# The last pair of expert rows added on TensorE with identity matmuls, and the fifth pair's sum moved ahead of the last product on VectorE

## The edit

Four products with the identity as the stationary operand add the four rows of each token of the last pair (`zpair[7]`, 512 columns each) to the second bank of the last shared product, ahead of its addition to `xres`. VectorE waits for them before it adds that bank, and no longer runs `sum_pair` for pair 7. `sum_pair` for pair 4 stands one place earlier, ahead of the last `shared_hidden`. The store of the last pair waits for the bank's addition in place of the pair's sum.

```diff
+        pair_added = sem("pair_added")
...
             if t == AHEAD_OF_SHARED:
                 eng.wait_ge(sd_out, 2 * (B - 1) + 1)
+            elif t == PAIRS - 1:
+                eng.wait_ge(sd_out, 2 * B)
             else:
                 eng.wait_ge(z_sum, t + 1)
...
             for k in range(down, SH_STEPS):
                 shared_down(k)
 
+            pe.wait_ge(ld_z[PAIRS - 1], 32)
+            for j in range(TOPK):
+                mm = pe.matmul(o_bank[1][:, :], ident[:, :], zpair[PAIRS - 1][:, :, j, :], start=False, stop=j == TOPK - 1,
+                               skip_group_check=True)
+            mm.then_inc(pair_added, 1)
...
                 for i in range(2):
+                    if b == B - 1 and i:
+                        dve.wait_ge(pair_added, 1)
                     r = xres[:, b * QT + 2 * i:b * QT + 2 * i + 2, :]
...
             sum_pair(dve, link, 3)
+            sum_pair(dve, link, 4)
             shared_hidden(SH_UPS + 3)
-            sum_pair(dve, link, 4)
             sum_pair(dve, link, 5)
             sum_pair(dve, link, AHEAD_OF_SHARED)
             dve.wait_ge(z_sum, AHEAD_OF_SHARED + 1)
             shared_sum(B - 1)
-            sum_pair(dve, link, 7)
```

## What the kernel has to compute

```python
logits = flat @ router_w.T + router_bias              # 32 experts
scores = softmax(logits)
topk_scores, topk_idx = top_k(scores, 4)              # then normed to sum 1
h = silu(flat @ gate_w[e].T) * (flat @ up_w[e].T)     # for each expert e
sel = (h @ down_w[e].T) of the 4 experts chosen
out = (sel * topk_scores).sum(axis=1)
out = out + (silu(flat @ sgate_w.T) * (flat @ sup_w.T)) @ sdown_w.T   # the shared expert
return x + out
```

## Baseline

| | us |
|---|---|
| median of 3 runs | 584.33 |
| lowest and highest | 582.68, 586.7 |
| the profiled execution's own time | 587.87 |
| its span in the profile | 586.1 |
| TensorE busy in the span | 518.6 (88%) |
| VectorE busy in the span | 386.0 (66%) |
| last product's end to last VectorE operation's end, in the span | 573.9 to 583.5 |

### Profiler output for the unedited kernel

The page is one execution under the profiler, slowest core; times in us unless marked ns, Lnnn a source line. Parts: engine busy times, 40 slices in busy tenths (PEclk is TensorE's granted clock), DMA queues, the critical chain, the costliest instruction groups (busy, mean ns, idle before and its releaser), DMA issues.

```text
span 586.1 us, 11246 instructions
## 1 busy us (share of the span) xinstructions
PE 518.6 (88%) x2811; PEld 300.6 (51%) x2812; DVE 386.0 (66%) x1231; ACT 310.3 (53%) x642; POOL 273.4 (47%) x370
## 2 busy tenths in 40 slices
PE   3376999998999888989998898989999999999991
PEld 2132223333343233323423555539999999999661
DVE  3567697668968778888774237335666666666278
ACT  2211666675665655646567212126777777778210
POOL 5712650260813372503352047725777778777300
PEclk9767999999999898988999999998999999999996
DMA  6466284036500169101101995874655556555495
GB/s 195 140 204 192 71 198 91 29 93 164 114 2 29 55 198 247 60 1 39 57 13 47 375 433 195 274 223 131 178 171 174 172 167 177 171 174 157 184 371 217
DMA packets 60104, 90.57 MB, mean 155 GB/s; under 512 B 8262, under 2 KB 50854, under 8 KB 59558
## 3 DMA queue, kind: packets, MB, share of 16 engines
q1 hardware_dynamic: 47862, 64.72, 36.8%
q0 software_dynamic: 7680, 21.37, 10.2%
q10 hardware_dynamic: 4528, 4.07, 2.1%
HBM read 55.56 MB, written 34.28 MB: 153 GB/s over the span
## 4 chain that ended last, share of the span: by engine, by line
PE 62%; DVE 15%; DMA 8%; SPq 7%; issue 5%; ACT 2%; POOL 1%; ACTq 0%; DVEq 0%
PE m_bank L794 15%; PE o_bank L701 7%; PE m_bank L687 6%; PE s_bank L675 6%; PE misc L615 4%; DVE mx L1287 4%; PE s_bank L804 4%; PE s_bank L784 4%; PE misc L804 4%; SPq L509 3%; DMA weights<-mturn 3%; PE s_bank L737 2%; PE m_bank L737 2%; SPq L447 2%; PE misc L638 2%
## 5 line engine op out<-in xcount | busy, mean ns | idle before, releaser
L1287 DVE TENSOR_REDUCE mx<-m_bank 128x1 f32<-128x512 f32 x256 | 163.7, 680 | 59.7 <-PE m_bank L687 58.8
L903 ACT ACTIVATE weights<-s_bank 128x512 f32<-128x512 f32 x256 | 141.3, 605 | 99.6 <-PE s_bank L675 99.2
L687 PE MATMUL m_bank<-weights 96*128 96x512 bf16 x256 | 103.4, 409 | 27.7 <-DVE mx L1287 14.6
L1116 POOL DMA_INDIRECT choice_rows<-late,dest_k x96 | 94.1, 980 | 33.5 <-POOL dest_k L1108 22.5
L675 PE MATMUL s_bank<-weights 99*128 99x512 bf16 x256 | 98.8, 393 | 7.6 <-DMA weights<-mturn 5.8
L794 PE MATMUL m_bank<-late,early 128*128 128x128 f32 x768 | 103.0, 278 | 0.1
L794 PEld LDWEIGHTS m_bank<-late,early 128*128 128x128 f32 x768 | 94.9, 194 | 0.4 <-ACT early L934 0.3
L1077 POOL DMA_INDIRECT slot_rows<-xrow,slot_i x64 | 62.4, 975 | 47.5 <-DVEq L1278 27.9
L701 PE MATMUL o_bank<-weights 128*32 128x512 f32 x512 | 71.2, 629 | 0.0
L687 PEld LDWEIGHTS m_bank<-weights 96*128 96x128 bf16 x256 | 29.2, 115 | 77.5 <-DVE mx L1287 47.5
L675 PEld LDWEIGHTS s_bank<-weights 99*128 99x128 bf16 x256 | 26.0, 102 | 68.2 <-ACT weights L903 31.2
(11 more groups left out here) (169 smaller groups left out, 751.9 us busy)
## 6 DMA issues: line engine op xcount, KB each, us to landing
late<-slot_rows SPq DMA_DIRECT2D x96, 134.0 KB
weights<-in_wall SPq DMA_DIRECT2D x4, 3072.0 KB, 21.5
weights<-parts SPq DMA_DIRECT2D x36, 256.0 KB, 5.4
weights<-choice_rows SPq DMA_DIRECT2D x16, 512.0 KB, 5.4
parts<-early SPq DMA_DIRECT2D x16, 384.0 KB, 2.5
slot_rows<-zeros SPq DMA_DIRECT2D x33, 134.0 KB, 3.0
weights<-parts SPq DMA_DIRECT2D x18, 128.0 KB, 2.6
early<-in_ctxT SPq DMA_DIRECT2D x4, 512.0 KB, 5.1
```

Source lines behind the costliest of these rows:

```text
L687: pe.matmul(m_bank[n % M_BANKS][:, :], qs[b % 2][0:SHIFT_ROW, h, t:T:QT], ks[b % 2][0:SHIFT_ROW, h, :], start=True, stop=True).then_inc(m_ ...
L903: act.activation(expo[s % P_RING], s_bank[s % S_BANKS][:, :], ACT.Exp, scale=SCALE).then_inc(exp_done, 1)
L1116: pool.indirect_dma_start(choice_rows, bass.IndirectOffsetOnAxis(ap=dest_k[r][:, 0:1], axis=0), yo[:, r, :], None).then_inc(z_out[r], 16)
L1287: dve.tensor_reduce(mx[:, g % 2, t * GH + j:t * GH + j + 1], m_bank[n % M_BANKS][:, :], AX.X, ALU.max, negate=True).then_inc(m_done, 1)
```

## Measured

Run time went up by 0.62%.

| | before | after |
|---|---|---|
| median, us (22 runs each) | 584.49 | 588.36 |
| lowest and highest, us | 580.35, 587.02 | 581.8, 591.67 |
| the profiled execution's own time, us | 587.87 | 589.38 |
| its span, us | 586.1 | 587.5 |

The ratio of the runs is 1.0062, with a 95% interval from 1.0039 to 1.0085: the change makes the kernel slower by 2.3 to 5.0 us. The ratio leaves out three of the 22 executions after the change (590.58 to 591.67 us) as slow, over 1.5% above the fastest; the median without them is 587.99 us. The forecast was 0.3% slower; the median lies 1.0 us above its range.

A forecast was written before the change was run, and what follows sets the result against it. TensorE's products behind the last rows were to bound the end: landing 577.3 to 578.0, products 6.8 us, bank 0.7 us, so 1.3 to 2.0 us later than before, hiding VectorE's 5.2 us gain. Forecast 586.0 us, range 582.6 to 587.4.

The forecast's parts named there:

- VectorE's chain loses two sums: At the end on VectorE: pair seven's sum goes (2.7 us), pair four's moves into a gap (about 2.6 us more).
- TensorE waits for the last rows, and the clock falls in the wait: Behind the last shared product: TensorE idles from 573.9 to 577.3 or 578.0 us, the granted clock by then at 0.50.
- The rows land at 577.3 to 578.0: Pair seven's last load: issued at 571.9, median landing 5.4 us, so 577.3; bytes still move between 577 and 578 us.
- The store's price: One store that now falls earlier shares the queues with the last load: 0.7 us at most at 385 GB/s.
- The four products take 6.8 us at the low clock: TensorE's new products after the landing: 6.8 us, as two of 512 columns took 3.38 us at that clock.
- The sum: At the kernel's end: products end at 584.1 to 584.8, bank's addition (0.7 us) at 584.8 to 585.5, against 583.47 before.

## Review

### Why the prediction was right on the direction and too small in size

The main cause of the measured outcome: the change moves the last pair's addition from VectorE to TensorE, and there it stands as wait, products and bank addition in a row behind the landing of the last rows. In the trace after, the rows land at 578.78 us, the products run from 578.82 to 584.20 and the bank is added by 584.93: 6.2 us behind the landing. Before, VectorE added the pair in 2.7 us (580.80 to 583.47), at its own place in the queue, 2.9 us after the landing at 577.9. When the four products read rows that had landed long before, which leaves the last pair out of the result, the kernel went from 1.0062 to 0.9925 of the time before, and the stretch from the last gate to the end of VectorE's work from 15.8 to 9.8 us (13.0 before). With the products alone, the fifth pair's sum in its old place, the ratio was 1.0068: the loss is theirs.

Step by step:

- VectorE's chain loses two sums, about 5.2 us. Right that this is hidden, but the gain was put too high. After the change VectorE was ready for the second bank at 578.39, 9.2 us behind the last gate; before, it began that bank 9.7 us behind it (580.21). The sum of the fifth pair (`zpair[4]`) overran its gap by 0.8 us, VectorE waited 1.09 us for the rows of `zpair[6]`, and then it idled 5.84 us for the products. With products that need not wait, the stretch from the last gate to VectorE's end was 3.2 us shorter than before, not 5.2 (one profile). The move of the fifth sum alone shortened it by 2.6 us, as predicted, though its timed ratio, 0.9997 (0.9963 to 1.0031), does not resolve that.
- TensorE waits for the last rows, and the clock falls in the wait. Right. The granted clock was 0.50 when the products began. The Trainium skill's page "TensorE: Matmul & The Clock Gate" (Loop structure matters more than you think) says that a long DMA wait between products lets TensorE fall back to its lower clock; the trace agrees, with 1.00 at 574 us and 0.50 at 576 in a gap of 5.5 us.
- The rows land at 577.3 to 578.0. This is the step that failed, by its size. Put on the clock of the profile before, where the last gate stands 1.32 us later, the products began at 578.82 + 1.32 = 580.1 us, 2.1 to 2.8 us behind the forecast. Two errors are in it. The median of 5.4 us from issue to landing was used for the last load, which before landed 6.0 us after its issue, at 577.9. And the loads were taken to keep their rate, with one more store in their way at 0.7 us; the landing was 29.8 us after the first issue against 27.6, so 2.2 us later. The store's price was not the error: with the fifth sum moved and nothing else, as many bytes of stores went ahead of the last landing as after the change (1.56 MB, against 1.31 before), and it came at 27.8 us. The rate was: from the first issue to the last landing 334 GB/s moved after the change and 352 before. All the stores together do cost time, as the loads share their engines with them: with the eight stores held back until the rows were there, the landing came at 25.1 us and the kernel took 0.9957 of the time before. By an estimate, 1.56 MB at 334 GB/s are 4.7 us. The Trainium skill's page "DMA: Bandwidth & Descriptors" (Issuing engines are not separate DMA queues) says that transfers issued by different engines run on the same 16 DMA engines and interleave; the held stores agree, with a landing 4.7 us earlier.
- The four products take 6.8 us at the low clock. Too long: they took 5.38, as the clock came back to full at about 582 us, in the middle of them. With five more products on TensorE in its wait, the granted clock stayed at 1.00, the four took 3.70 us and the ratio was 1.0016. So the clock cost 1.7 us in the traces, where the forecast had 3.3.
- The sum. Products from 577.3 to 578.0, 6.8 us long, and 0.7 us for the bank gave a tail 1.3 to 2.0 us longer than before. It was 2.8: 2.1 to 2.8 us more for the landing and 1.4 us less for the products. The median difference of the runs, 3.9 us, is a further 1.1 us above the tail's; no single profile accounts for that part, and the interval of 2.3 to 5.0 us holds both.

What stays open is why the loads ran slower. The stores' order is not it, as the rows were late (29.6 us) in the old order too, and their bytes are not. In the trace after, from 561.9 to 563.9 us, only loads moved, at 285 GB/s, where loads alone had moved at 418 from 553.9 to 554.9. Nor is it anyone's wait: with four products that nobody waits for, added to the kernel before, the landing was at 30.9 us, and yet that kernel took 0.9992 of the time before, since VectorE still did the last sum. One profile for each kernel can't part the longer program from chance.

### What to carry to other kernels

Work moved to an idle engine can lose where its operands land last, as here: date the last operand's landing by its own row, with the transfers that share its engines, and count everything that then stands behind it. A short operation at a late place on a busy engine can hide a late operand; the same work on an idle engine pays the wait, and on TensorE the clock that falls in the wait as well. Where loads feed the end of a kernel, holding back the stores that compete with them is worth a try.

### What was not expected of the hardware

The prediction did not count on what all the stores cost the loads. Holding 2.1 MB of stores behind 8.39 MB of loads, in the changed kernel, brought the last landing from 29.8 to 25.1 us after the first issue, and the whole kernel to 0.9957 of the time before (0.9933 to 0.9981), although the stores then ran at the end.

Long before the four products ran, the transfers after the change were already slow in places, at a high busy share of the DMA engines: in the windows of the trace after, 182 GB/s at a share of 0.78 where the neighbouring one has 364 at 0.95, and later 285 GB/s at 0.95, with loads alone (the last two columns are the share and GB/s).

```profile
558.00:559.00 1.00, 1.00 (x5) 0.76 (x4) 1.00 (x1) 0.00 (x0) 0.00 (x0) 1.00 0.95 364
559.00:560.00 1.00, 1.00 (x4) 0.44 (x3) 0.93 (x3) 0.00 (x0) 0.00 (x0) 1.00 0.78 182
...
561.90:563.90 2.00, 2.00 (x10) 1.74 (x10) 1.93 (x3) 0.60 (x1) 0.00 (x0) 1.00 0.95 285
```

In this trace the busy share of the DMA engines is thus no measure of what they moved.
